# Gathered neighbour rows in a ring of three parts, with a running maximum

### Which function is being tuned?

```python
scores = jnp.where(mask, pri, neg_inf)
vals, idx = jax.lax.top_k(scores, S)              # S = 25
feats = jax.vmap(lambda x, i: x[i])(X, idx)
feats = jnp.where(valid[..., None], feats, neg_inf)
agg = feats.max(axis=2)
agg = jnp.where((degree <= S)[..., None], jnp.maximum(agg, 0.0), agg)
h = jnp.concatenate([X, agg], axis=-1)
out = jax.nn.relu(jnp.einsum('bnf,fo->bno', h, W) + b)
```

### Which lines change?

The two buffers become a ring of three parts, each with room for nine rows; a tile's 25 rows go to them as 9, 8 and 8. GpSimd waits for each part and fills it. VectorE reduces part 0 into the first row of part 1, part 1 (nine rows, this one among them) into the first row of part 2, and part 2 into `agg`. The reductions of parts 0 and 1 of tile n+1 stand at the end of the iteration of tile n, before and after the third group of mixing steps; the reduction of part 2 stands where the whole one stood.

```diff
+PARTS = (9, 8, 8)
+NPART = len(PARTS)
+PART_ROWS = 9
+FIRST_ROW = [sum(PARTS[:c]) for c in range(NPART)]
...
+        ring = gathered[:, :, :].rearrange("p s c -> p (s c)")[:, 0:NPART * PART_ROWS * C].rearrange(
+            "p (q c) -> p q c", q=NPART)
...
-        rows_gathered = [sem(f"rows_gathered{s}") for s in range(2)]
+        rows_gathered = [sem(f"rows_gathered{c}") for c in range(NPART)]
...
-            sp.wait_ge(gather_free, TOTAL + 2)
+            sp.wait_ge(part_free, NPART * TOTAL + NPART)
...
-                    pool.wait_ge(gather_free, n + 1)
                     pool.wait_ge(indices_ready, n + 1)
-                    pool.sem_inc(gathers_begun, 1)
-                    for k in range(S):
-                        pool.indirect_dma_start(
-                            out=gathered[:, s, k * C:(k + 1) * C], out_offset=None, in_=tables[own],
-                            in_offset=bass.IndirectOffsetOnAxis(ap=indices[:, s, k:k + 1], axis=0),
-                        ).then_inc(rows_gathered[s], 16)
+                    for c in range(NPART):
+                        pool.wait_ge(part_free, NPART * n + c + 1)
+                        pool.sem_inc(gathers_begun, 1)
+                        for j in range(PARTS[c]):
+                            row, k = PART_ROWS - PARTS[c] + j, FIRST_ROW[c] + j
+                            pool.indirect_dma_start(
+                                out=ring[:, c, row * C:(row + 1) * C], out_offset=None, in_=tables[own],
+                                in_offset=bass.IndirectOffsetOnAxis(ap=indices[:, s, k:k + 1], axis=0),
+                            ).then_inc(rows_gathered[c], 16)
...
-            v.sem_inc(gather_free, 2)
+            v.sem_inc(part_free, NPART)
...
+            def running_maximum(m, c):
+
+                if c > 0:
+                    v.drain()
+                v.wait_ge(rows_gathered[c], 16 * PARTS[c] * (m + 1))
+                v.tensor_reduce(ring[:, c + 1, 0:C], ring[:, c, :].rearrange("p (k c) -> p c k", k=PART_ROWS), AX_X,
+                                ALU.max).then_inc(part_free, 1)
+
+            running_maximum(0, 0)
+            running_maximum(0, 1)
+            v.drain()
+
             def pair(b, i, prepare, finish, mixing):
...
-                    v.wait_ge(rows_gathered[s], 16 * S * (p + 1))
+                    v.wait_ge(rows_gathered[2], 16 * PARTS[2] * (n + 1))
                     if exists(n + 2):
                         table_indices(s)
-                    v.tensor_reduce(agg[:, :], gathered[:, s, :].rearrange("p (k c) -> p c k", k=S), AX_X, ALU.max
-                                    ).then_inc(gather_free, 1)
+                    v.tensor_reduce(agg[:, :], ring[:, 2, :].rearrange("p (k c) -> p c k", k=PART_ROWS), AX_X, ALU.max
+                                    ).then_inc(part_free, 1)
...
                     if exists(n + 4):
                         unpack_segments()
+                    if exists(n + 1):
+                        running_maximum(n + 1, 0)
                     if mixing:
                         mix_steps(b, i, s, 2)
+                    if exists(n + 1):
+                        running_maximum(n + 1, 1)
+                        v.drain()
```

More of the change, by code:

```diff
@@ L229, in adj_ffn @@
         indices_ready = sem("indices_ready")
-        gather_free = sem("gather_free")
+        part_free = sem("part_free")
         gathers_begun = sem("gathers_begun")
```

### What did one profiled run look like?

How to read it: one execution, slowest core, us unless ns; L and a number is a source line. 1 busy time by engine, 2 the same in 40 slices (tenths; PEclk the granted TensorE clock), 3 DMA queues, 4 the chain that set the end, 5 groups by cost and what they waited for, 6 DMA issues and landing times.

```text
span 4240.2 us, 39680 instructions
## 1 busy us (share of the span) xinstructions
PE 2818.5 (66%) x7792; PEld 1412.5 (33%) x7792; DVE 3106.9 (73%) x5765; ACT 1446.8 (34%) x4940; POOL 3064.3 (72%) x3252
## 2 busy tenths in 40 slices
PE   4455556665668666676677666677667776777668
PEld 1222223332334333342333333333333332334336
DVE  6767768867778767787777877777768787778643
ACT  2333433433333433343333342333423343333220
POOL 6777777777777777777777777777777777777740
PEclk6666667776777777777676776767677776678677
DMA  7555555555555565555555665556555555555533
GB/s 248 161 176 162 164 172 161 164 192 175 175 173 185 187 195 176 174 180 194 178 175 171 194 202 173 175 170 198 187 187 176 172 189 187 169 173 182 164 112 102
DMA packets 342740, 747.27 MB, mean 176 GB/s; under 512 B 73195, under 2 KB 189551, under 8 KB 326128
## 3 DMA queue, kind: packets, MB, share of 16 engines
q0 software_dynamic: 153600, 419.64, 32.9%
q1 hardware_dynamic: 170480, 291.64, 20.0%
q10 hardware_dynamic: 18432, 33.56, 2.1%
HBM read 660.67 MB, written 83.89 MB: 176 GB/s over the span
## 4 chain that ended last, share of the span: by engine, by line
POOL 31%; PE 23%; DVE 14%; issue 13%; ACT 6%; DVEq 6%; DMA 4%; ACTq 2%; SPq 1%; POOLq 0%
POOL sb_gathered L583 31%; DVE sb_agg L761 8%; PE bank L1211 5%; DVEq L763 5%; PE bank L1150 4%; ACT sb_expo L986 3%; DMA sb_gathered<-normed_table,sb_indices 2%; PE bank L1138 2%; PE bank L1231 1%; PE bank L1284 1%; PE bank L1268 1%; PE bank L1212 1%; ACTq L979 1%; DMA sb_sw_cur<-turned_weights 1%; ACT sb_swt_out L997 1%
## 5 line engine op out<-in xcount | busy, mean ns | idle before, releaser
L583 POOL DMA_INDIRECT sb_gathered<-normed_table,sb_indices x3200 | 3052.5, 954 | 1020.4 <-issue 984.3
L761 DVE TENSOR_REDUCE sb_agg<-sb_gathered 128x256 f32<-128x6400 f32 x128 | 1404.6, 10974 | 8.0 <-DMA sb_gathered<-normed_table,sb_indices 8.0
L1211 PE MATMUL bank<-sb_gnn_w,sb_h_t 128*128 128x256 f32 x1024 | 470.1, 639 | 729.0 <-ACT sb_h_t L1026 729.0
L986 ACT ACTIVATE sb_expo<-bank,sb_head_neg 128x64 f32<-128x64 f32 x1024 | 304.5, 323 | 1328.8 <-DVE sb_head_neg L738 1328.8
L1211 PEld LDWEIGHTS bank<-sb_gnn_w,sb_h_t 128*128 128x128 f32 x1024 | 316.7, 324 | 835.7 <-ACT sb_h_t L1026 769.0
L1150 PE MATMUL bank<-sb_mask,sb_pack 128*128 128x256 bf16 x1024 | 483.8, 630 | 51.8 <-ACT sb_mask L980 50.5
L997 ACT ACTIVATE sb_swt_out<-bank 128x128 f32<-128x128 f32 x512 | 134.4, 277 | 925.2 <-PE bank L1157 925.2
L1160 PE MATMUL bank<-sb_sw,sb_xn 128*128 128x512 f32 x512 | 384.2, 895 | 0.0
L1206 PE MATMUL bank<-sb_ident,sb_agg_f 128*128 128x128 f32 x256 | 70.1, 366 | 415.9 <-DVE sb_agg_f L764 415.7
L1231 PE MATMUL bank<-sb_wlog,sb_xn_t 128*128 128x512 f32 x512 | 265.9, 644 | 60.6 <-ACT sb_xn_t L1037 60.6
L641 DVE TENSOR_SCALAR sb_indices<-sb_first 128x25 uint32<-128x25 f32 x128 | 25.7, 201 | 341.8 <-DMA sb_gathered<-normed_table,sb_indices 341.5
(11 more groups left out here) (198 smaller groups left out, 3664.6 us busy)
## 6 DMA issues: line engine op xcount, KB each, us to landing
sb_adj_t<-in_adj SPq DMA_DIRECT2D x128, 1024.0 KB, 6.6
sb_gathered<-normed_table,sb_indices POOLq DMA_INDIRECT x3200
turned_weights<-sb_swt_out ACTq DMA_DIRECT2D x128, 256.0 KB, 4.9
sb_sw_cur<-turned_weights SPq DMA_DIRECT2D x112, 256.0 KB
sb_x_t<-in_x SPq DMA_DIRECT2D x128, 128.0 KB, 6.3
sb_xn_t<-normed_table SPq DMA_DIRECT2D x128, 128.0 KB, 6.1
x_rows<-sb_x SPq DMA_DIRECT2D x128, 128.0 KB
sb_ln_x<-in_x SPq DMA_DIRECT2D x112, 128.0 KB
```

Of the source, the lines that this page charges most:

```text
L583: pool.indirect_dma_start(out=gathered[:, s, k * C:(k + 1) * C], out_offset=None, in_=tables[own], in_offset=bass.IndirectOffsetOnAxis(ap= ...
L761: v.tensor_reduce(agg[:, :], gathered[:, s, :].rearrange("p (k c) -> p c k", k=S), AX_X, ALU.max).then_inc(gather_free, 1)
L986: last = nc.scalar.activation(expo[:, cols], bank[5][:, cols], ACT.Exp, bias=head_neg[:, h:h + 1], accum_out=head_sum[:, h:h + 1])
L1211: mm(bank[4][:, 0:C], h_t[:, k, :], wg[:, k, :], start=(k == 0), stop=False)
```

### What were the times without the change?

| | before |
|---|---|
| time, median of 3 runs | 4236.76 us (4232.39 to 4241.39) |
| the profiled execution's own time | 4242.06 us |
| its span | 4240.2 us |
| GpSimd busy | 3064.3 us (72%) |
| VectorE busy | 3106.9 us (73%) |
| TensorE busy | 2818.5 us (66%) |
| ScalarE busy | 1446.8 us (34%) |
| mean DMA rate | 176 GB/s |

### What did the forecast say?

The prediction took GpSimd's issue of gathers to bound the kernel. Longer waits, +18 at the start, +140 in mixing stages, +35 elsewhere, -7 at the end, gave about +185 us less some overlap: 4405 us, range 4300 to 4500.

### What happened to the run time?

New time over old: 1.009, so slower.

The changed kernel takes 4276.58 us (median of 4 runs, 4274.18 to 4278.64); beside it the kernel before took 4234.88 us (4 runs). The ratio is 1.009, with a 95% interval of 1.0078 to 1.0101: about 0.9% slower. The mean TensorE clock granted is nearly the same in both profiled runs, 0.712 of full speed before and 0.708 after. The experiments ran on another chip, on which the kernel before took 4244.3 us, so ratios to it are what is compared across the two.

What follows compares the result with a forecast made beforehand.

Steps and rivals of the forecast that it cites:

- lost depth: GpSimd's gather buffer: a ring of one tile replaces a buffer of two, so 2 us of slack replace 15.
- +140 us for the mixing stages: Seven mixing stages: tiles exceeding the pace by about 31 us per batch lose perhaps 25 against some 5 now.
- +35 us for the ordinary tiles: Tiles outside the start and the mixing-stage lateness: each loses half a microsecond, +35 us in all.
- What bounds the kernel: Where the change acts, GpSimd bounds the kernel, issuing 3200 row gathers from 33.2 to 4084.8 us, one per 1.27 us.
- GpSimd was held for 36.1 us before: Kernel before: VectorE held GpSimd's gathers for 36.1 us in all, so little because of the buffer of two tiles.
- The start, +18 us: Start: VectorE frees part 0 at about 82 us, while GpSimd has issued tile 0 by 64.5: +18 us.
- The slack in an ordinary tile, 2 us in place of 15: After a tile's landing, part 0 is released in 24 us and GpSimd needs it after 26: 2 us of slack.
- The shorter last reduction, -7 us: End of the kernel: the last reduction is 7 us shorter.
- Three reductions for 11.9 us in place of 11.0: VectorE, each tile: the reduction cut in three takes about 4.0 us each, 11.9 for 11.0.
- The strongest way to a faster kernel: VectorE has each maximum 7 us earlier; the 36 us of holds go, giving 4212 us; chance of faster 0.06.

### Why was the prediction right in direction and wrong in size?

The forecast was 4405 us, from 4300 to 4500; measured were 4276.6 us, 41.7 more than before where some 170 had been forecast. The reason given, lost depth, was right. Two terms of the sum failed: the +140 us for the mixing stages, which cost 31, and the +35 us for the ordinary tiles, which cost nothing.

The main cause of the slowdown is the lost depth of the buffer. The ring holds one tile where two buffers held two, so that GpSimd, whose gathers set the length of the kernel, stands still whenever VectorE is late by more than a slack of some 7 us: 74 us of waiting beyond the ordinary gaps for 25.6 us before. With the same three reductions in the same places, but two rings of three parts, these waits fell to nothing and the kernel took 4210.4 us for 4244.3 us of the kernel before, timed beside it on another chip, ratio 0.9917, although VectorE was as busy as in the changed kernel (3256.2 and 3254.1 us). So the added 147 us of VectorE work are not the cause.

- *What bounds the kernel: the issue of 3200 gathers by GpSimd.* Right. The last gather came 45.5 us later and the span grew by 36.6 us.
- *GpSimd was held for 36.1 us before.* Misread in part: 35 of the gaps booked there hold the ordinary 0.30 us too, so 25.6 us were lost.
- *The start, +18 us: GpSimd must wait for VectorE's setup before tile 1.* Right: one wait of 17.3 us beyond the ordinary gap. With the first tile's two reductions moved into an earlier wait of VectorE's setup, it was gone, and about 14 us of the time with it (ratio 1.0056 for 1.009).
- *The slack in an ordinary tile, 2 us in place of 15; half a microsecond lost by each, +35 us.* This step failed. Worked out over 40 ordinary tiles the slack is 4.6 to 9.6 us, in the mean 7, and ordinary tiles lost nothing. Two terms were off. First, a gather was taken to land 6.1 us after its issue, by the line on landings in the view of the tile. But the list of DMA issues has no landing time for the gathers (their row ends with the count), and it has them for the few other transfers that use the same memory, with medians from 2.1 to 8.7 us, so that line most likely tells of those. The wait itself shows that a gather lands sooner: VectorE went on 2.75 us after the start of a tile's last gather. The Trainium skill, in "DMA: Bandwidth & Descriptors", section "Anatomy of one DMA — SWDGE (gpsimd) path", gives about 2.0 us plus the bytes over 436 GB/s for a DMA on that path, by which 131 KB would be an estimated 2.3 us; the trace is near that and far from 6.1. Second, the way from a tile's landing to the release of part 0 was put at 24 us from one tile; over ordinary tiles it takes 20.1 to 24.1 us, in the mean 22, since iterations differ in what they hold. By the same landing time the old slack was more than 15 us too: an estimated 18.7, from the 29.7 us after which GpSimd reaches the tile after the next and the 11.0 us of the old reduction.
- *The mixing stages, 25 us lost per batch for 5 before, +140 us.* The mechanism was right, the size was wrong. Measured are 1.6 us in the first stage, 8.2 to 10.7 us in the next five and 5.1 in the last, 56.5 us in all for 25.5 before: +31. All lateness over the pace had been counted as lost. But a slack of 7 us covers the iterations of 33 to 35 us; only the sixth of a stage goes beyond it, the one with the convolution's SiLU (an activation, 6.1 us of VectorE's work) and in all stages but the first a wait of 6.5 to 8.4 us for TensorE in it. The loss follows its length: 38.8 us in the first stage, where 1.6 us were lost, 40.8 in the last with 5.1, and 43 to 44 in the four with 10 to 11. With the reduction of part 0 put ahead of that wait in the sixth iteration, GpSimd stood still for 5.2 us twice in the third stage, where it had lost 9.0 and twice 0.8 us, and the kernel took 4295.2 us, ratio 1.0121: an earlier place of that one reduction does not help where the iteration stays as long.
- *The shorter last reduction, -7 us.* Right: 146.5 us follow the last gather for 155.4, 8.9 less.
- *Three reductions for 11.9 us in place of 11.0.* Near: 12.2 us per tile. It doesn't reach the end by itself, as the two rings show.
- *The strongest way to a faster kernel: the maximum comes 7 us earlier and VectorE's lateness vanishes.* It did not with one ring: the longest iteration became shorter (43.7 us for 48.2 in the third mixing stage), but a slack of 7 us does not cover it. With two rings the way is open, ratio 0.9917: no wait of GpSimd is left, the last gather came 21.3 us earlier than in the kernel before, and the part behind it was 9.4 us shorter.

Together: +48.4 of waits, -8.9 behind the last gather, -2.3 as the gathers were busy for 3050.2 us and not 3052.5, and -0.5 as the first started earlier, which makes the 36.6 us between the spans but for 0.1.

The early place of part 0 made the kernel slower by some 13 us (0.0031 of 4244) and not merely no faster, and its trace has 13 us more of GpSimd's waits. Of these 6.2 are in the first mixing stage, where VectorE waited 6.4 us for rows that had not landed and the iteration lasted 45.3 us for 38.8; in the kernel that had both this and the early start of the first tile, the same stage lost 5.3 us more than with the early start alone. Left open are the 2.8 us more at the start, in one execution each, and whether a place for part 0 behind TensorE's finish and before the SiLU would have won anything.

### What carries over to other kernels?

- Before a buffer is made shallower, take the longest iteration of its consumer, not the mean one, and set it against the slack: the mean decides whether every tile loses, the longest one what a batch loses. Here an ordinary iteration had 7 us to spare in the mean, and one in sixteen was 7 to 12 us over the pace.
- Work taken in parts as it lands paid here only where the depth stayed. The same running maximum cost 0.9% in a ring of one tile and won 0.8% in two.
- Before one operation is moved ahead of a wait inside a late iteration, look at two things: whether its input has landed there, and which wait comes next. Here the moved reduction waited 3.3 to 6.4 us for its rows, and VectorE's next scan 5.4 to 5.7 us for TensorE where it had waited 1.4 to 1.7.

### What did the runs show of the hardware that was not expected?

- A gather of 128 rows of 1 KB released its waiter 2.75 us after its issue began, with the DMA engines busy for 57% of the time (from 1500 to 2000 us).
- Three waits and three increments per tile on GpSimd in place of one cost nothing that can be seen: the gap between gathers stayed 0.30 us and their mean time was 953 ns for 954. A wait of 0.30 us in the list of waits is therefore an ordinary gap.
- A reduction of 128 x 2304 elements took 4.0 to 4.1 us, that of 128 x 6400 10.98 us: 1.77 and 1.72 ns per element of a partition, so cutting it in three cost little beyond the two rows read again.
